# A layer norm folded into the gate and expert results, and a reordered set-up and scan entry, in a state-space and mixture-of-experts block

**Profile.** How to read it: one execution, slowest core, us unless ns; L and a number is a source line. 1 busy time by engine, 2 the same in 40 slices (tenths; PEclk the granted TensorE clock), 3 DMA queues, 4 the chain that set the end, 5 groups by cost and what they waited for, 6 DMA issues and landing times.

```text
span 992.8 us, 15670 instructions
## 1 busy us (share of the span) xinstructions
PE 898.4 (90%) x4658; PEld 696.0 (70%) x4658; DVE 748.5 (75%) x2015; ACT 532.9 (54%) x1037; POOL 464.2 (47%) x533
## 2 busy tenths in 40 slices
PE   4999999897678878867699999999999999999997
PEld 3787888786455555545577787778777877787776
DVE  5687879664688897866587878777877888787875
ACT  2787778677799998974232333333333333233330
POOL 2145578887487888865613343134232440340000
PEclk8999999998789997979899999999999999999999
DMA  5226775556346454633401413104013131040000
GB/s 173 85 87 217 196 197 178 136 130 197 98 144 179 143 167 129 192 109 149 170 25 39 149 42 119 71 21 170 29 44 139 42 146 45 21 169 21 21 6 37
DMA packets 63689, 110.07 MB, mean 111 GB/s; under 512 B 18538, under 2 KB 44436, under 8 KB 60564
## 3 DMA queue, kind: packets, MB, share of 16 engines
q1 hardware_dynamic: 54388, 90.23, 28.8%
q0 software_dynamic: 7168, 18.03, 6.0%
q10 hardware_dynamic: 2080, 1.19, 0.6%
HBM read 61.51 MB, written 47.92 MB: 110 GB/s over the span
## 4 chain that ended last, share of the span: by engine, by line
PE 59%; DVE 10%; POOL 8%; ACT 7%; issue 6%; DMA 5%; another core or an unknown queue 1%; ACTq 1%; SPq 0%; DVEq 0%; POOLq 0%
PE bank L1469 33%; PE bank L1405 5%; PE bank L1378 5%; PE bank L1174 4%; POOL sm L735 4%; PE bank L1433 2%; ACT rg L979 2%; ACT dtri L987 2%; PE bank L1185 1%; DMA score_scratch<-score 1%; DVE bst L1660 1%; PE bank L1321 1%; PE bank L1417 1%; DMA xin<-rows_scratch,turn 1%; DMA res_gate_scratch<-rg 1%
## 5 line engine op out<-in xcount | busy, mean ns | idle before, releaser
L804 POOL TENSOR_TENSOR ssm<-ssm,rg 128x512 f32<-128x512 f32 x30 | 35.2, 1196 | 266.3 <-DVE ssm L1958 266.3
L1469 PE MATMUL bank<-wexph,xhl 128*128 128x512 f32 x512 | 145.9, 407 | 7.6 <-DVE xf L2072 7.6
L1469 PE MATMUL bank<-wexph,cr 128*128 128x512 f32 x512 | 143.2, 401 | 0.1
L792 POOL DMA_INDIRECT xtm<-y_scratch,idxu x112 | 111.2, 993 | 61.3 <-issue 30.3
L1469 PEld LDWEIGHTS bank<-wexph,xhl 128*128 128x128 f32 x512 | 94.2, 191 | 30.7 <-DVE xf L2072 9.8
L1469 PEld LDWEIGHTS bank<-wexph,cr 128*128 128x128 f32 x512 | 93.4, 188 | 21.9 <-DVE ysb L2072 1.7
L735 POOL TENSOR_TENSOR sm<-sm,rg 128x512 f32<-128x512 f32 x80 | 102.1, 1276 | 9.2 <-DVE rg L1884 3.1
L979 ACT ACTIVATE rg<-dists,aown 128x512 f32<-128x512 f32 x128 | 82.4, 733 | 4.7 <-POOL sm L735 4.7
L1884 DVE TENSOR_TENSOR rg<-rg,bank 128x512 f32<-128x512 f32 x112 | 72.3, 680 | 16.5 <-PE bank L1321 13.6
L2067 DVE SCALAR_TENSOR_TENSOR xf<-bank,soft,xf 128x256 f32<-128x256 f32 x128 | 57.2, 480 | 32.8 <-PE bank L1469 17.4
L1469 PE MATMUL bank<-wexpl,xhl 128*128 128x512 f32 x256 | 81.4, 399 | 0.0
(11 more groups left out here) (317 smaller groups left out, 2046.9 us busy)
## 6 DMA issues: line engine op xcount, KB each, us to landing
xin<-in_x SPq DMA_DIRECT2D x16, 1024.0 KB, 6.8
res_gate_scratch<-rg SPq DMA_DIRECT2D x16, 1024.0 KB, 11.3
rg<-res_gate_scratch SPq DMA_DIRECT2D x8, 2048.0 KB
y_scratch<-ysb SPq DMA_DIRECT2D x16, 512.0 KB, 2.9
out<-stage SPq DMA_DIRECT2D x16, 512.0 KB, 2.7
rows_scratch<-stage SPq DMA_DIRECT2D x8, 580.0 KB
bc_scratch<-r SPq DMA_DIRECT2D x16, 288.0 KB
rows_scratch<-xr SPq DMA_DIRECT2D x6, 580.0 KB
```

The lines of the kernel that those rows point to most:

```text
L792: pool.indirect_dma_start(out=xtm[:, t, h * P:(h + 1) * P], out_offset=None, in_=y_d[b // GB].rearrange("q p s c -> (q p s) c"), in_offset ...
L804: pool.tensor_tensor(z[:, k, :], z[:, k, :], rg[:, k, cols], ALU.add).then_inc(z_ready.sem, 1)
L1469: last = pe.matmul(bank[4 + i][:, :], x_[:, k, i * P:(i + 1) * P], w[:, 2 * ep * KC + k:2 * ep * KC + k + KC + 1:KC, :], start=(n + k == 0 ...
```

**Old kernel.**

| | before |
|---|---|
| median of 3 runs | 995.79 us (995.49 to 996.45) |
| the profiled execution's own time | 994.54 us |
| its span | 992.8 us |
| busy TensorE (PE) / its weight loads (PEld) | 898.4 us (90%) / 696.0 us (70%) |
| busy VectorE (DVE) / ScalarE (ACT) / GpSimd (POOL) | 748.5 (75%) / 532.9 (54%) / 464.2 us (47%) |
| mean granted TensorE clock | 0.958 of full |
| share of the chain that ended last | PE 59%, DVE 10%, POOL 8%, ACT 7%, issue 6%, DMA 5% |

**Task.**

```python
# mixer, on x normalised over channels
xz = silu(in_proj_w @ xn + in_proj_b);  x_ssm, res, gate = split(xz, 3)
xf = silu(depthwise_conv3(x_ssm) + dw_b)              # along the 1024 positions
dbc = dbc_w @ xf + dbc_b                              # dt, B (8 states), C (8 states) for each of 2 heads
dt = softplus(dt);  x_h, dt, B, C gathered by perm    # perm: argsort of a Moebius-mapped score, per head
h_t = exp(dt_t * A) * h_{t-1} + dt_t * B_t * x_t;  y_t = C_t . h_t + D * x_t
y = y gathered back by argsort(perm);  y = y * silu(gate) + res
x = x + silu(out_proj_w @ y + out_proj_b)
# feed-forward, on tokens t = x transposed
tn = (t - mean(t)) / sqrt(var(t) + 1e-5)              # over the 256 channels of a token
p = softmax(tn @ gate_w + gate_b);  w = p * (p >= 0.1);  w = w / sum(w)
t = t + sum_e w[:, e] * (tn @ expert_w[e] + expert_b[e])
```

**Modification.** In the feed-forward stage the tokens go to the gate and the experts without being normalised. With raw products, tn @ W = rstd * (t @ W) - rstd * mean * colsum(W). The gate's results get a shift (mean times the column sums of the gate's weights) subtracted and are multiplied by rstd before the softmax. The experts' weights are multiplied by rstd, and the mean's part goes into the existing matmul with the experts' biases: its stationary operand, three blocks of 32 rows of which 8 were used, now has in 8 further rows the negative column sums of the experts. These sums are made in batch 7 by 33 matmuls of 256 columns and 2 small ones. The normalisation of t, its transposes back to channels and ScalarE's square root are gone; GpSimd makes rstd by a power. The high part of t is taken from t by channels, which is there before t by tokens. The order of the work in a step is changed on TensorE, VectorE and ScalarE, and VectorE's loop starts after its first step, which is written out.

At set-up ScalarE copies the high parts of the projection weights, which VectorE did, and the first increments of semaphores move from ScalarE to GpSimd and VectorE. At the turn into the scan, GpSimd gathers chunk 0 in its batch 6, the exponentials of chunk 0 stand behind a SiLU of batch 7, and the first product of chunk 0 is issued in batch 7. In the last two chunks the gather of y's second half is cut into three parts, and the first output projection stands between the last chunk's products.

```diff
--- before.py
+++ after.py
...
+                if b == NB - 2:
+                    pool.wait_ge(order_loaded, 16 * HEADS)
+                    rows_of_all_stored(pool, GB)
+                    for i in range(2):
+                        pool.wait_ge(x_full[i].sem, x_full[i].at(NB, 0))
+                    gather_rows(Chunk(0))
...
             for b in range(NB - 1):
                 batch(b)
-            pool.wait_ge(order_loaded, 16 * HEADS)
-            rows_of_all_stored(pool, GB)
             for k in range(2):
                 pool.wait_ge(xn1_full[k].sem, xn1_full[k].at(NB, 0))
-            gather_rows(Chunk(0))
             gather_rows(Chunk(1))
+            up_to_token(Chunk(0))
             softplus_ratio(softplus_power(NB - 2))
-            up_to_token(Chunk(0))
             softplus_back(NB - 2)
             up_to_token(Chunk(1))
...
+                if q == CHUNKS - 2:
+                    for h in range(HEADS):
+                        pool.wait_ge(y2_full[h].sem, y2_full[h].at(q - 1, 1))
+                    gather_first(1, second_half[0:3])
                 if q == CHUNKS - 1:
-                    for h in range(HEADS):
-                        pool.wait_ge(y2_full[h].sem, y2_full[h].at(q - 2, 1))
-                    gather_first(1, [(t, h) for t in range(TPH, NT) for h in range(HEADS)])
+                    gather_first(1, second_half[6:8])
...
+            def deviation3(v):
+                pool.wait_ge(stats3.sem, stats3.at(v, 1))
+                pool.tensor_tensor(rstd[:, 0:TPH], mv[:, 0:TPH, 1], root[:, 0:TPH], ALU.pow).then_inc(rstd3.sem, 1)
+
             def front3(b, hf, ahead):
                 z_of(b, hf)
                 if ahead:
                     gather(b + 1, hf)
-
+                deviation3(2 * b + hf)
+
+            deviation3(0)
             z_of(0, 1)
-            for k in range(KC):
-                pool.wait_ge(xn_full[k].sem, xn_full[k].at(0, 1))
             gather(1, 0)
+            deviation3(1)
             gather(1, 1)
...
-            for s in counted:
-                if s.start == 1:
-                    act.sem_inc(s.sem, 1)
...
                 silu_xf(b, 1)
                 if not ahead:
-                    act.wait_ge(consts_ready, 1)
                     rows_high(Chunk(0))
-                    block_decays(Chunk(0))
-                    store_rows(b - 1)
                 act.wait_ge(gate_stored.sem, gate_stored.at(b, 0))
                 silu_of(b, 4)
                 if ahead:
                     high_part(b + 1, 1 - par)
                 gate_silu(b, 0)
+                if not ahead:
+                    act.wait_ge(consts_ready, 1)
+                    state_decay(Chunk(0))
+                    block_decays(Chunk(0))
+                    store_rows(b - 1)
                 silu_of(b, 5)
...
+            for k in range(KC):
+                one, two = bank[2 + 4 * k], bank[3 + 4 * k]
+                act.wait_ge(weights_t, 3 * (k + 1))
+                for w, src in ((win[0][:, k, 0:512], one[:, :]), (win[0][:, k, 512:MI * P], two[:, 0:MI * P - 512]),
+                               (wout[0][:, k, :], two[:, 2 * P:4 * P])):
+                    act.activation(w, src, ACT.Copy).then_inc(weights_high, 1)
...
-            def x3_high(v, par, banks):
+            def x3_high(v, par):
                 for k in range(KC):
-                    act.wait_ge(xn_full[k].sem, xn_full[k].at(v, 1))
-                    act.activation(x3h[par][:, k, :], bank[banks[k]][:, :], ACT.Copy).then_inc(x3h_ready.sem, 1)
-
-            def gate_exp(v, par):
+                    act.wait_ge(t_ready.sem, t_ready.at(v, k + 1))
+                    act.activation(x3h[par][:, k, :], tcm[:, k, :], ACT.Copy).then_inc(x3h_ready.sem, 1)
+
+            def gate_logits(v):
                 act.wait_ge(m3_full[0].sem, m3_full[0].at(v, 2))
                 act.activation(lgt, bank[2][0:E, :], ACT.Copy).then_inc(m3_free[0].sem, 1)
+
+            def gate_exp(v, par):
...
+            def expert_sums():
+
+                pe.wait_ge(kbd_zero, 6)
+                pe.wait_ge(wexp_low, WEXP_PARTS)
+                pe.matmul(bank[1][0:2 * E, 0:C], ident[0:E, 0:2 * E], expb[:, :], start=True, stop=False)
+                for e in range(E):
+                    for k in range(KC):
+                        for w in wexp:
+                            last = (e, k) == (E - 1, KC - 1) and w is wexp[1]
+                            pe.matmul(bank[1][0:2 * E, 0:C], minus_one[:, E - 1 - e:3 * E - 1 - e], w[:, e * KC + k, :],
+                                      start=False, stop=last)
+                for k in range(KC):
+                    last = pe.matmul(bank[1][:, C:C + E], ones, gateraw[:, k, :], start=(k == 0), stop=(k == KC - 1))
+                last.then_inc(sums_full, 1)
...
                     sums_of(Chunk(0))
+                    expert_sums()
                     in_proj(b, par, 3, 4)
                     rows_of(Chunk(0))
                     times_of(Chunk(0))
...
                     dbc_by_tokens(b)
                     in_proj(b, par, 5, MI)
                     sums_of(Chunk(1))
+                    products(Chunk(0), 0, 1)
                     rows_of(Chunk(1))
                     states(Chunk(0))
...
-            def normalised_by_channels(v, xn=xn3, banks=(0, 1)):
-                pe.wait_ge(xn3_ready.sem, xn3_ready.at(v, TPH))
-                for k in range(KC):
-                    pe.wait_ge(t_copied[k].sem, t_copied[k].at(v, 1))
-                    transpose_tiles(bank[banks[k]], lambda i: xn[:, i, k * P:(k + 1) * P]).then_inc(xn_full[k].sem, 1)
...
-            def step3(b, hf, ahead, y_ahead):
+            def step3(b, hf, ahead):
 
 
                 v, par = 2 * b + hf, hf
                 nxt = 1 - par
                 experts(v, par, 2, 4)
                 weights_by_experts(v, par)
+                if ahead:
+                    y_by_channels(b if hf == 0 else b + 1, nxt)
                 experts(v, par, 4, 6)
                 weighted_biases(v)
+                experts(v, par, 6, 9)
                 if ahead:
                     out_proj(v + 1)
-                experts(v, par, 6, 9)
+                experts(v, par, 9, 12)
                 if ahead:
                     t_by_tokens(v + 1)
-                experts(v, par, 9, 14)
-                if ahead:
-                    normalised_by_channels(v + 1)
-                experts(v, par, 14, 16)
+                experts(v, par, 12, 14)
                 if ahead:
                     logits(v + 1, nxt)
-                    experts(v + 1, nxt, 0, 1)
+                experts(v, par, 14, 15)
+                if ahead:
                     logits_by_tokens(v + 1)
-                    experts(v + 1, nxt, 1, 2)
+                experts(v, par, 15, 16)
+                if ahead:
+                    experts(v + 1, nxt, 0, 2)
                 result_by_channels(v, par, ahead)
-                if y_ahead:
-                    y_by_channels(b + 1, hf)
...
+            for q in range(CHUNKS - 1):
+                body(q)
+            last_body()
             t_by_tokens(0, FRONT_BANKS)
-            for h in range(HEADS):
-                y_states(Chunk(CHUNKS - 1), h)
-            normalised_by_channels(0, xn0, FRONT_BANKS)
+            y_states(Chunk(CHUNKS - 1), 0)
+            for f in range(2):
+                pe.wait_ge(t_copied[f].sem, t_copied[f].at(0, 1))
+            for k in range(KC):
+                pe.wait_ge(x3l_ready[k].sem, x3l_ready[k].at(0, 1))
+            experts(0, 0, 0, 1)
+            y_states(Chunk(CHUNKS - 1), 1)
+            pe.wait_ge(k_ready.sem, k_ready.at(CHUNKS, 0))
+            logits(0, 0)
             y_kernel(Chunk(CHUNKS - 1), 0)
-            logits(0, 0)
-            pe.wait_ge(wexp_low, WEXP_PARTS)
-            experts(0, 0, 0, 1)
             logits_by_tokens(0)
             y_kernel(Chunk(CHUNKS - 1), 1)
             experts(0, 0, 1, 2)
             for h in range(HEADS):
                 pe.wait_ge(y2_used[h].sem, y2_used[h].at(CHUNKS, 0))
-            y_by_channels(0, 1)
             with pe.Fori(0, NB - 1) as b:
-                step3(b, 0, True, True)
-                step3(b, 1, True, True)
-            step3(NB - 1, 0, True, False)
-            step3(NB - 1, 1, False, False)
+                step3(b, 0, True)
+                step3(b, 1, True)
+            step3(NB - 1, 0, True)
+            step3(NB - 1, 1, False)
...
-            def normalise(own, v, par, xn=xn3):
-                dve.wait_ge(std3.sem, std3.at(v, 1))
-                own.did(dve.reciprocal(rstd[:, 0:TPH], std[:, 0:TPH]))
-                own.settle()
-                for i in range(TPH):
-                    dve.tensor_scalar(xn[:, i, :], ttm[par][:, i, :], mv[:, i, 0:1], rstd[:, i:i + 1],
-                                      ALU.subtract, ALU.mult).then_inc(xn3_ready.sem, 1)
-
-            def low_part(v, par, banks=(0, 1)):
+            def shifts(own, par):
+
```

(151 more changed lines are left out.)

81 lines of the change are left out of this document (33 added, 48 removed).

**Outcome.** New time over old: 0.9673, so faster.

The changed kernel takes 962.99 us (median of 8 runs, 960.09 to 965.85) against 995.64 us of the kernel before, measured beside it (8 runs). The ratio is 0.9673, 95% interval 0.9652 to 0.9695: faster by 3.3%, about 32 us. The profiled execution took 963.3 us, with a span of 961.6 us (992.8 before).

The account below looks back on a forecast made before the run. The prediction took TensorE to bound the feed-forward stage, so only removed TensorE work counts there. Gains of 13 + 3 + 5 + 4 = 25 us took 995.8 to about 971 us; it predicted 970 us, range 957 to 983.

Parts of the forecast that it names:

- 13 us in the feed-forward loop: Feed-forward steps: dropping eight transposes of normalised t saves TensorE about 0.87 us in each of 15 steps, 13 us.
- 3 us at set-up: Set-up: VectorE's 2.65 us copying of high weights moves to ScalarE, whose start loses semaphore counts; 3 us gained.
- 5 us at the turn into the scan: Chunk 0's 12.12 us gather, one batch earlier, is hidden; 35 small TensorE matmuls become the next limit; 5 us gained.
- 4 us at the turn out of it: Turn out of the scan: of 9.06 us between t's transposes and the gate's matmuls, 4 us come back without normalisation.
- the loop's first pass: Feed-forward loop's first pass: TensorE's 7.13 us wait at 494.93 left as it is, the pass being only moved; no gain.
- The way to the other side that the forecast named: Softmax pieces on VectorE delay result transposes 2 us in 15 steps, 30 us against 25, about 1001 us; slower 0.06.

**Why the forecast's direction and range held, and where its steps missed.**

The forecast was 970 us with a range of 957 to 983 us; the kernel took 962.99 us. It was a sum of four gains: 13 us in the feed-forward loop, 3 us at set-up, 5 us at the turn into the scan, 4 us at the turn out of it. The total held because gains that were put too low, and 4.7 us in the loop's first pass that were not forecast, outweighed a term of 5 us that came out with the wrong sign; that it landed within the range is in part luck.

**Main cause, the loop: right mechanism, size too small.** TensorE is the limit of the feed-forward stage: after the change it is busy 345.3 of 350 us at a granted clock of 1.00, with VectorE at 280.0 us. Eight transposes of the normalised t fell away in each step. With eight transposes put back and all else kept, the kernel took 982.38 us in place of 964.61: 17.8 us, more than half of the 32 us, hang on them. A step then takes 32.20 us in place of 31.33: 0.87 us, the forecast's figure to the hundredth. But the steps became 1.28 us shorter (32.61 to 31.33 us). The other 0.41 us is the net of the new order, read from start times: before, the transposes with the waits at them took 1.29 us of a step on average, 0.42 us more than when put back; ahead of the gate's matmuls 0.30 us went in every step; the new wait for the low part of the tokens' weights for the experts costs 0.60 us; the rest, some 0.3 us, is in pieces of about 0.1 us. These parts weren't measured by a run. Nor do they show as idle time: the profile's own idle time of TensorE over 13 steps rose, from 4.3 to 5.6 us. Over the 13 steps between the marks the 1.28 us make 16.6 us, with the stage's end (1.4 us) and the first pass's own share (1.3 us) 19.3 us in place of 13. The forecast counted the removed instructions and not the waits and gaps around them.

The cost of a transpose is the time until the next one starts, 0.108 us here by the kernel with them put back, while the profile's duration of one is 0.27 us. The Trainium skill, TensorE: Matmul & The Clock Gate, Part 4: PE-mode transpose, gives about 275 ns for a 128x128 transpose in bf16 in one kernel's context. The trace agrees on the duration, 271 to 274 ns for these fp32 ones; as an estimate, that page's figure times eight would have made 2.2 us per step, and the measured 0.87 us decides.

**Set-up: right sign, half the size.** The forecast gave 3 us, mostly for VectorE's copies of the high parts of the projection weights (2.65 us), which moved to ScalarE. The first projection starts 5.6 us earlier. With the first semaphore increments back on ScalarE it started 3.7 us later: these increments held ScalarE's first table load until 10.67 us instead of 0.80, and VectorE's first statistics wait for ScalarE's copy of x. By difference, the work on the weights accounts for the other 1.9 us, less than the 2.65 us of the copies: in the chain after, GpSimd's rstd (1.68 us from 12.77 us) stands where they stood, and before it ran beside them (from 16.10 us). In the chain before, those increments stood as many short "issue" pieces, and the forecast took them as part of an estimate without adding them up.

**Turn into the scan: wrong.** The forecast held that an earlier gather of chunk 0 would hide part of a 12.12 us transfer and gain 5 us net of the new matmuls. From batch 7's second half to chunk 0's columns the changed kernel takes 40.24 us, 5.15 us more than before. Without the 32 matmuls that sum the experts' weight matrices it was 35.86 us, against 35.09 before the change: the sums cost 4 us, and all that was meant to gain there, the early gather with it, gained nothing net. In the trace after, the sums stand in the chain, because VectorE's bias rows wait for them ahead of a convolution that ScalarE's exponentials need; and the first product, put ahead of chunk 0's states in TensorE's order, holds them for a 6.41 us wait for a load. So the removed transfer was replaced by another store and load on the path. Whether the states ahead of the product would bring the gain wasn't tried.

**Turn out of the scan: near in size, in part at another place.** The forecast gave 4 us, all of it between the transposes of t and the gate's matmuls. The marks show 5.0 us for the whole turn (three expert units that changed places taken out). From t to the gate's matmuls it is 6.81 us in place of 9.06, so 2.25 us lie there; 1.93 us lie ahead of t, from chunk 15's columns on, and 0.8 us behind the gate. Which of the moves gave them wasn't tried.

**First pass of the loop: missed.** The forecast left TensorE's 7.13 us wait at 494.93 us as it was. The first pass became 6.0 us shorter, of which a usual step's saving is 1.3 us. Of the other 4.7 us, 4.1 us are that wait, 7.13 us before and 3.07 us after; it follows waits of VectorE and ScalarE on something that the profile calls remote. The rest goes with the clock of TensorE, as an estimate by difference. Behind the 7.13 us wait the granted clock was 0.51 of full from 494.93 to 500.17 us, its lower level (1.2 GHz), and four matmuls of an expert unit took 2.07 us in place of 1.10; after the change it was 0.53 from 499.00 to 501.50 us. The windows of the first pass (stretch, its length, busy us of TensorE, its weight loads, VectorE, ScalarE and GpSimd with their instructions, granted clock, DMA share, GB/s) in the kernel before, in the changed kernel and with eight transposes put back:

```profile
482.55:524.09 41.54, 34.37 (x159) 26.99 (x158) 26.93 (x75) 11.27 (x17) 14.22 (x15) 0.88 0.16 52
```

```profile
479.56:515.07 35.51, 32.44 (x151) 25.82 (x150) 25.48 (x74) 10.04 (x15) 19.54 (x20) 0.95 0.21 66
```

```profile
481.55:523.27 41.72, 35.08 (x160) 27.54 (x159) 25.46 (x74) 10.02 (x15) 18.93 (x20) 0.92 0.17 57
```

With VectorE's first step put back into its loop the first pass took 34.9 us, so that move isn't the cause. With eight transposes put back it took 41.7 us, about as in the kernel before: TensorE waited 3.19 and 3.01 us in it, and the clock fell to 0.50 behind each. All four executions of that kernel were 16 us or more above 964.61 us, where 15 steps of 0.87 us make 13, so this isn't the chance of one profile. The early gathers alone aren't the cause either, as that kernel has them; the transposes bear on the long waits too. How they do, and what the engines wait for, stays open.

The sum of the parts in us: 19.3 + 5.6 + 5.0 + 4.7, with 0.9 us each in the batches and in the scan, less 5.15 at the turn, is 31.2 us, the difference of the two spans. The way to the other side that the forecast named, softmax work that holds back TensorE by 2 us a step, didn't come: the only wait that the list shows in the loop is the 0.4 us for the low part of the tokens' weights for the experts.

**What to carry to other kernels.**

In a stage where the profile shows the limiting engine busy throughout, removed work there is gained in full, and the waits and gaps that came with it change as well, here by 0.41 us a step beside 0.87; read them from start times, as the profile's idle column didn't show them. A transfer that leaves the chain is worth only what the next thing on the path leaves of it: follow the new order to the next wait, above all where one engine's small helper work (here the bias rows) stands ahead of what the others wait for. Start-up bookkeeping on an engine is real time: it belongs on one that nothing waits for.

**What the runs showed of the hardware.**

Some 10 us of ScalarE's start went into semaphore increments alone: with them its first table load came at 10.67 us, without them at 0.80.

In the first pass of the hardware loops VectorE and ScalarE showed waits of 3 to 12 us with a releaser outside the profile. In two profiles of the kernel before, the longest was VectorE's in one (8.66 us) and ScalarE's in the other (12.08 us). In later passes VectorE has a short one of the same name once per pass. In the timeline of the kernel with the increments on ScalarE:

```profile
551.03 0.48 DVE L2139 SCALAR_TENSOR_TENSOR xf<-bank,soft,xf 128x256 f32<-128x256 f32 x1 [1.07 <-remote]
...
613.68 0.48 DVE L2139 SCALAR_TENSOR_TENSOR xf<-bank,soft,xf 128x256 f32<-128x256 f32 x1 [1.05 <-remote]
```

They are 62.65 us apart, the time of one pass of two steps. The Trainium skill, Runtime: NRT & Kernel Launch, Instruction fetch mechanics, says that a taken branch to a target outside the instructions at hand forces a DMA fetch before execution goes on. A wait once per pass fits that; no run here shows that the long waits of the first pass are such fetches.
